# ScalarE casts the feed-forward weights' high parts, and TensorE multiplies ones at five waits of the state-space stage

### What is the reference?

```
# A: Taylor block with a gated feed-forward of width 1248
x = norm(x + approx(x) + (silu(x @ Wg.T) * (x @ Wu.T)) @ Wd.T)
# B: gated feed-forward of width 1376, each of the three products with a rank-16 addition
x = norm(x + lora(silu(lora(x, w1)) * lora(x, w3), w2))
# state space: projection, convolution over time, chunked scan over 128 heads, gate, group norm
x = norm(x + out_proj(groupnorm(ssd(silu(conv(x @ Wxbc.T)), dt) * silu(x @ Wgate.T))))
# D: feed-forward with ternary weights
x = norm(x + bitlinear(silu(bitlinear(x, g)) * bitlinear(x, u), d))
```

### What does the change do?

In the two feed-forward stages ScalarE makes w_hi in place of VectorE, from the ring's fifth tile to the second x tile of the state space: behind its silu of a tile it casts up to three tiles ahead in the ring, behind its hid_hi up to four. VectorE still subtracts w_lo, and waits for the cast; it now subtracts the fourth tile ahead before hid_lo, and not behind it. TensorE multiplies ones (6 to 8 times) ahead of five waits of the state-space halves 0, 1, 2 and 4, into bank 0.

```diff
--- before.py
+++ after.py
@@ -279,6 +279,8 @@
 
         def total_of(part):
             return bank[3][:, D - 4 + part.start:D - 4 + part.stop]
+
+        SPLIT_A_FROM, SPLIT_A_TO = SPLIT_RING, nth["x", 1]
 
         def threshold_of(i):
             return i % 2 if i < S13 else 2
@@ -455,6 +457,8 @@
 
             def high():
                 n = split_order[split[0]]
+                if split[0] == SPLIT_A_TO + 1:
+                    v.wait_ge(S.split_hi, split[0])
                 wait_split(v, split[0])
                 v.tensor_copy(split_tile(w_hi, *n), wtile(*n)).then_inc(S.split_hi, 1)
                 split[0] += 1
@@ -463,7 +467,10 @@
 
                 while split[0] <= k:
                     n = split_order[split[0]]
-                    high()
+                    if SPLIT_A_FROM <= split[0] <= SPLIT_A_TO:
+                        split[0] += 1
+                    else:
+                        high()
                     v.wait_ge(S.split_hi, split[0])
                     v.tensor_tensor(split_tile(w_lo, *n), wtile(*n), f32(split_tile(w_hi, *n)), ALU.subtract)\
                      .then_inc(S.split_lo, 1)
@@ -487,8 +494,8 @@
                     at = nth[kind + "13", n] + SPLIT_RING
                     split_upto(min(at - 1, end))
                     hidden(base + n)
+                    split_upto(min(at, end))
                     hidden_low(base + n)
-                    split_upto(min(at, end))
                     next(aside, None)
 
             def hidden_low(m):
@@ -888,6 +895,16 @@
                 c = LORA_HALVES[n % 2]
                 a.activation(lora_right[LR * (n // 2):LR * (n // 2 + 1), c], lora_raw[:, c], ACT.Copy).then_inc(S.lora_hi, 1)
 
+            split = [SPLIT_A_FROM]
+
+            def high_upto(last):
+
+                while split[0] <= min(last, SPLIT_A_TO):
+                    if split[0] == SPLIT_A_FROM:
+                        a.wait_ge(S.split_hi, SPLIT_A_FROM)
+                    high(split[0])
+                    split[0] += 1
+
             turned(0)
             a.wait_ge(S.par_in, 16)
             a.activation(fact[:, :], pc("disc", 0, ORDERS), ACT.Exp, scale=-1.0).then_inc(S.fact_done, 1)
@@ -895,7 +912,9 @@
             a.activation(up_s[:, :], bank[7][:, 0:N], ACT.Copy).then_inc(S.up_copied, 1)
             for m in range(A_TILES):
                 silu(m)
+                high_upto(nth["A13", m] + SPLIT_RING - 1)
                 hidden_high(m)
+                high_upto(min(nth["A13", m] + SPLIT_RING, nth["B13", 1]))
                 if m >= STREAM_FIRST:
                     load_upto(min(m - STREAM_FIRST, STREAM - 1))
                 if m == LORA_AT:
@@ -915,16 +934,20 @@
             for t in range(2):
                 root(t, t)
             turned(1)
+            high_upto(nth["B13", 0] + SPLIT_RING - 1)
             a.wait_ge(S.low_mm, 1)
             a.activation(low[0:L3, :], bank[6][0:L3, 0:N], ACT.Copy, scale=LORA_SCALE).then_inc(S.low_hi, 1)
             for m in range(A_TILES, A_TILES + B_TILES):
                 silu(m)
+                high_upto(min(nth["B13", m - A_TILES] + SPLIT_RING - 1, nth["x", 0]))
                 hidden_high(m)
+                high_upto(min(nth["B13", m - A_TILES] + SPLIT_RING, nth["x", 0]))
                 for i in abs_beside(m):
                     sizes(i)
                     load_after("size", [i])
             a.wait_ge(S.low2_mm, 1)
             a.activation(low2[0:L3, :], bank[6][0:L3, 0:N], ACT.Copy, scale=LORA_SCALE).then_inc(S.low2_hi, 1)
+            high_upto(nth["x", 1])
             for t in range(2):
                 root(2 + t, t)
             turned(2)
@@ -1097,10 +1120,10 @@
 
         @block.tensor
         def _(pe):
-            def keep_awake(n):
+            def keep_awake(n, to=bank[7]):
 
                 for _ in range(n):
-                    pe.matmul(bank[7][:, 0:P], ones[:, :], ones[:, :], start=True, stop=True)
+                    pe.matmul(to[:, 0:P], ones[:, :], ones[:, :], start=True, stop=True)
 
             def turn_x(s):
 
@@ -1341,6 +1364,7 @@
                 if 1 <= q <= HALVES:
                     if q == 1:
                         cb_products(0)
+                        keep_awake(7, bank[0])
                         pe.wait_ge(S.dt_t_done, 3)
                     cs_rows(q - 1)
                     turn_half(q - 1)
@@ -1361,10 +1385,13 @@
                         bc_products(q // 2 + 1)
                     x_products(q, 1)
                 if q == 0:
+                    keep_awake(8, bank[0])
                     pe.wait_ge(S.dt_v, 6)
                     for i, t in enumerate((past_w[:, :], dts[:, OWN], cs[:, OWN])):
                         mm = pe.transpose(bank[7][:, P * i:P * (i + 1)], t, ident)
                     mm.then_inc(S.dt_turned, 1)
+                if q in (2, 4):
+                    keep_awake(8, bank[0])
                 if 2 <= q <= HALVES:
                     y_products(q - 2)
                 if q % 2 and q >= 5:
@@ -1373,6 +1400,8 @@
                     if q < HALVES and q % 2 == 0:
                         pe.wait_ge(S.cb_done, q + 2)
                     elif q < HALVES and q // 2 + 1 < GROUPS:
+                        if q == 1:
+                            keep_awake(6, bank[0])
                         pe.wait_ge(S.bc_conv, 6 * (q // 2 + 1) + 6)
                     else:
                         pe.wait_ge(S.g_silu, q - 1)
```

### What does the profiler show before the change?

The page is one execution under the profiler, slowest core; times in us unless marked ns, Lnnn a source line. Parts: engine busy times, 40 slices in busy tenths (PEclk is TensorE's granted clock), DMA queues, the critical chain, the costliest instruction groups (busy, mean ns, idle before and its releaser), DMA issues.

```text
span 517.0 us, 8604 instructions; the slowest of 8 cores (500.8 to 517.0 us)
## 1 busy us (share of the span) xinstructions
PE 476.0 (92%) x3197; PEld 400.5 (77%) x3197; DVE 373.0 (72%) x693; ACT 322.8 (62%) x544; POOL 233.3 (45%) x134
## 2 busy tenths in 40 slices
PE   7999698999977889989899999999998989989995
PEld 7988546999977779979787888879787767635893
DVE  3889836757868766686979869698977868855324
ACT  1213443324456997998888988879795895733422
POOL 0100000000030667778678878778795684770020
PEclk9999989999998897979999999999999997989898
DMA  7888995589852675786787896879769664472000
GB/s 221 241 258 264 234 260 179 145 237 243 249 162 91 201 210 160 207 199 165 206 264 220 260 264 194 255 215 288 222 171 256 213 231 165 162 263 104 1 3 20
DMA packets 32824, 102.17 MB, mean 198 GB/s; under 512 B 3744, under 2 KB 3872, under 8 KB 32752
## 3 DMA queue, kind: packets, MB, share of 16 engines
q1 hardware_dynamic: 21312, 75.08, 46.9%
q10 hardware_dynamic: 11296, 25.89, 19.3%
q0 software_dynamic: 176, 0.67, 0.6%
HBM read 101.27 MB, written 0.26 MB: 196 GB/s over the span
## 4 chain that ended last, share of the span: by engine, by line
PE 40%; DVE 22%; DMA 14%; ACT 8%; issue 7%; POOL 7%; ACTq 0%; SPq 0%; DVEq 0%; POOLq 0%
DMA raw_ring<-w_x 6%; PE bank L83 6%; PE bank L84 5%; PE bank L85 5%; DVE w_lo L468 5%; PE bank L1325 5%; PE bank L1410 4%; PE bank L1305 4%; DMA raw_ring<-w_B 4%; POOL w_lo L386 3%; DVE w_hi L459 3%; PE bank L1215 3%; DVE x_conv_and_silu L646 2%; DMA raw_ring<-w_gate 2%; PE bank L1301 2%
## 5 line engine op out<-in xcount | busy, mean ns | idle before, releaser
L386 POOL TENSOR_TENSOR w_lo<-raw_ring,w_hi 128x1024 fp32r<-128x1024 f32 x62 | 154.1, 2505 | 198.7 <-DVE w_hi L459 126.9
L83 PE MATMUL bank<-x_turned_hi,w_hi 128*128 128x256 f32 x436 | 125.9, 289 | 3.2 <-DVE x_turned_lo L503 3.2
L84 PE MATMUL bank<-x_turned_lo,w_hi 128*128 128x256 f32 x436 | 124.0, 284 | 0.0
L85 PE MATMUL bank<-x_turned_hi,w_lo 128*128 128x256 f32 x436 | 123.9, 284 | 0.0
L646 DVE SCALAR_TENSOR_TENSOR x_conv_and_silu<-bank,par,x_conv_and_silu 128x255 f32<-128x255 f32 (+2 forms) x192 | 77.4, 473 | 17.6 <-ACT x_conv_and_silu L966 17.6
L83 PEld LDWEIGHTS bank<-x_turned_hi,w_hi 128*128 128x128 f32 x436 | 84.0, 193 | 4.9 <-DVE x_turned_lo L503 3.8
L84 PEld LDWEIGHTS bank<-x_turned_lo,w_hi 128*128 128x128 f32 x436 | 84.2, 193 | 1.1 <-issue 0.2
L85 PEld LDWEIGHTS bank<-x_turned_hi,w_lo 128*128 128x128 f32 x436 | 84.1, 193 | 0.0
L846 ACT ACTIVATE w_hi<-raw_ring 128x1024 fp32r<-128x1024 f32 x60 | 62.0, 1052 | 20.7 <-DMA raw_ring<-w_x 17.3
L1325 PE MATMUL bank<-whole_ring,y_turned 128*128 128x512 f32 x128 | 58.8, 607 | 0.0
L596 DVE SCALAR_TENSOR_TENSOR ternary<-stream,thr,above 128x1024 fp8e4<-128x1024 f32 x24 | 34.4, 1459 | 28.3 <-ACT above L884 28.2
(11 more groups left out here) (178 smaller groups left out, 936.8 us busy)
## 6 DMA issues: line engine op xcount, KB each, us to landing
stream<-w_D ACTq DMA_DIRECT2D x48, 512.0 KB, 5.9
raw_ring<-w_x SPq DMA_DIRECT2D x32, 512.0 KB, 5.3
raw_ring<-w_gate SPq DMA_DIRECT2D x32, 512.0 KB, 8.3
whole_ring<-w_out SPq DMA_DIRECT2D x32, 512.0 KB, 8.5
raw_ring<-w_B SPq DMA_DIRECT2D x17, 512.0 KB, 6.3
raw_ring<-w_A SPq DMA_DIRECT2D x15, 512.0 KB, 5.7
whole_ring<-w_bc SPq DMA_DIRECT2D x8, 512.0 KB, 6.8
whole_ring<-w_fuse SPq DMA_DIRECT2D x4, 512.0 KB, 7.0
```

Source lines behind the costliest of these rows:

```text
L83: pe.matmul(out, lh, rh, start=start, stop=False)
L84: pe.matmul(out, lh, rl, start=False, stop=False)
L85: return pe.matmul(out, ll, rh, start=False, stop=stop)
L386: g.tensor_tensor(split_tile(w_lo, *n), wtile(*n), f32(split_tile(w_hi, *n)), ALU.subtract)\
```

### How fast was the old version?

| | |
|---|---|
| times of 3 runs | 516.82, 521.11, 521.93 us (median 521.11) |
| the profiled execution | 519.28 us; span 517.0 us on its slowest core (2) |
| spans of the 8 cores | 500.8 to 517.0 us |
| mean granted TensorE clock | 0.957 (core 2) to 0.983 (cores 1 and 7) |
| busy share | TensorE 92%, VectorE 72%, ScalarE 62%, GpSimd 45% |
| chain that ended last | TensorE 40%, VectorE 22%, DMA 14%, ScalarE 8% |

### What was expected?

The prediction took TensorE to bound both feed-forward stages. It summed 521 + 4 (waits in A) + 7.5 (waits in B) + 6 (clock drops) - 7 (ones) = 531 us, range 511 to 547.

### What happened to the run time?

New time over old: 1.0235, so slower.

The changed kernel takes 530.96 us (median of 4 runs, 528.86 to 536.15) against 520.55 us beside it, a ratio of 1.0235 (95% interval 1.0187 to 1.0284): 2.4% slower. The spans of the eight cores are 514.9 to 534.2 us in the profiled execution.

What follows compares the result with a forecast made beforehand.

Steps and rivals of the forecast that it cites:

- The main cause: Stages A and B: ScalarE's casts stand behind silu, so hid_lo of odd tiles from 3 comes late; slower by over 1%: 0.65.
- Price of a cast: Path to hid_lo in stages A and B: each cast on ScalarE was put at 1.05 us.
- Waits in A and B: TensorE waits about 2.1 us in A (three tiles), 1.6 in B (four), about 1 at B's last: +4 and +7.5 us.
- The path to hid_lo: Stages A and B, odd tiles: from the end of the tile's products to hid_lo, 6.1 us, with semaphore hops about 6.5.
- Clock behind the waits: Behind TensorE's long waits the clock can drop, one such stretch having lost 3.4 us; 6 us added for a few drops.
- The ones: First state-space halves: ones cover TensorE's waits, a clock drop or two on the slowest core vanishes; about -7 us.
- The sum: Whole kernel: 521 + 4 + 7.5 + 6 - 7 = 531 us.
- The other outcome: Casts early enough: stage A's waits of about 3 us and state-space drops go, 508 us; faster by over 1%: 0.22.

### Why the time came out as predicted, though two of its terms were too large

**The main cause, right.** The forecast was that the casts would make the kernel slower in spite of unloading VectorE, because hid_lo of odd tiles would come late. That is what happened. ScalarE works in order; behind the silu of an odd tile it casts two weight tiles, one ahead of hid_hi and one behind it, and VectorE subtracts both ahead of hid_lo. This is the chain of waits of the changed kernel in stage B on core 6 (start us, length us, what; pieces under 0.1 us are left out):

```profile
123.88 0.13 PE bank L85
124.14 0.17 issue
124.32 1.06 ACT w_hi L853
125.40 1.23 DVE w_lo L475
126.62 0.35 DVE bank L515
127.02 0.26 issue
127.28 1.06 ACT w_hi L853
128.37 1.23 DVE w_lo L475
129.59 0.35 DVE hid_lo L503
129.94 0.14 issue
130.07 0.45 PE bank L1199 x2
```

The products of tile 5 end at 124.0. Cast 1.06, subtraction 1.23, product 0.35, then hid_hi (the chain books it partly under "issue", 0.26), cast 1.06, subtraction 1.23, hid_lo 0.35: TensorE starts down of that tile at 130.07, 6.1 us after its products, and had 4.7 us of other work. It waits 1.34 us. Four of these steps, the two casts and the two subtractions, are work for weight tiles three and four places ahead, and each of the two swaps that follow takes one cast and one subtraction off the path. The proof is in the order: with hid_lo put back ahead of the later subtraction stage B took 66.4 us, and with the earlier cast put ahead of the silu 65.5 us, against 71.5 in the changed kernel and 63.8 before. The kernel with hid_lo put back took 513.14 and 515.14 us in two runs; the one with the cast ahead of the silu had a ratio to the kernel before of 0.9968, in place of 1.0235. Every cast was still on ScalarE in both.

The Trainium skill, page "PSUM — Partial Sum Buffer", section "Engine vs sequencer instructions", says that ScalarE's queue is a strict FIFO. The trace agrees: the first cast of this tile starts at 124.32 us, right behind its silu at 124.03, though the weight tile could have been cast before: with that cast put ahead of the silu, one of stage B started at 114.57 us and the silu behind it at 115.53 (core 2).

**Price of a cast, right.** It was taken as 1.05 us on ScalarE, from casts of the state space; those of the changed kernel average 1046 ns, against 0.71 us on VectorE. For an operation of this kind the Trainium skill, page "VectorE: DVE Perf Modes", in its section "The TRN2 errata — SBUF-src ops pay a fixed extra latency per instruction", gives ScalarE 224 cycles and one per element at 1.2 GHz; for 1024 elements that makes an estimate of 1.04 us, and the trace agrees.

**Waits in A and B, about right.** The forecast was +4 us in A and +7.5 us in B. Measured, as means over the cores: +5.1 us (5.8 to 10.9) and +6.8 us (0 to 6.8). The path to hid_lo was put at 6.5 us, 0.4 of it for hops between engines; 6.1 were measured. In A one tile was missed: the wait of tile 1 (2.4 us), which stands in the backlog of two casts behind tile 0 as well. The waits of tiles 3, 5 and 7 are 1.81 us each in A, forecast 2.1, and 1.34 us in B, forecast 1.6. The fourth wait that was forecast for B at 1.6 us was 0.37, and the one at its last tile 2.45 where 1 was forecast, so part of the match is luck.

**Clock behind the waits, sized too high.** 6 us were added for drops of the clock; the time at 1.2 GHz up to the end of stage B rose by 7.2 us as a mean of the cores, which costs half of that, 3.6 us. Of the 24 waits of 1.81 us on the eight cores 7 were followed by a drop, of the 24 of 1.34 us none; the last wait of B, 2.45 us, was followed by one on every core.

**The ones, sized much too high.** They were to win 7 us, by covering waits of TensorE in the first state-space halves so that its clock would not drop there. Without them the same kernel took 532.8 us, so they won about 2, less than the two intervals can tell apart; alone in the kernel before they gave 515.1 us, a ratio of 0.9974 whose interval holds 1. The step that failed is that a drop of the clock at those waits costs TensorE time that sets the end. The ones did cut the time at 1.2 GHz, from 13.6 to 4.7 us between the start of the state space and its first output product, which is 4.5 us of TensorE's time; the stretch became 0.9 us shorter. (In the changed kernel without the ones it had 14.5 us at 1.2 GHz and the length of before.) At first TensorE is not what sets the pace there: up to the wait for the decays in half 2 the stretch took 43.0 us before, 43.0 in the changed kernel without the ones and 43.9 with them, though the time at 1.2 GHz in it was 6.0, 6.5 and 0.4 us. With the ones alone in the kernel before it took 44.4 us. Why it is longer with the ones was not tried. The timeline of TensorE in the changed kernel, core 6, at that wait:

```profile
205.97 1.95 PE L1126 MATMUL bank<-ones 128*128 128x128 f32 x16
210.27 1.54 PE L1324 MATMUL bank<-x_past,cb 128*128 128x512 f32 x2 [2.36 <-issue]
```

and of ScalarE, same core and time:

```profile
205.28 2.00 ACT L853 ACTIVATE w_hi<-raw_ring 128x1024 fp32r<-128x1024 f32 x2 [0.52 <-ACT stream L877]
207.19 1.00 ACT L989 ACTIVATE x_conv_and_silu<-bank,par 128x256 f32<-128x256 f32 x2
208.09 1.05 ACT L853 ACTIVATE w_hi<-raw_ring 128x1024 fp32r<-128x1024 f32 x1
209.04 1.13 ACT L1012 ACTIVATE hid<-bank,cs_t 128x128 f32<-128x128 f32 x4
```

TensorE has done its ones at 207.9 and waits another 2.36 us, until ScalarE, after three casts and two taps, has made the four pieces of the decays (209.04 to 210.2). The profile names no releaser for this wait ("issue"); the code waits there for these pieces among others, and they are the last to be done. Where much of the wait is left behind the ones the clock drops all the same: the stretch from 210 to 214 us ran at a mean of 0.60. The same drop stands at this place on five of the eight cores, those with 1.54 to 2.36 us left. The gain that remains lies behind it: from the same wait two halves later to the first output product the stretch took 30.1 us before, 28.6 in the changed kernel without the ones and 27.1 with them.

**The sum.** 521 + 17.5 - 7 = 531 us was forecast, and 530.96 us measured. As means of the eight cores A and B grew by 15.6 us, the first state-space halves shrank by 0.9 and the rest of the state space by 2.0, and the span grew by 12.9, from 509.7 to 522.6; the median time grew by 10.4, and the difference lies in which core is the slowest and in the spread of the runs. Two terms that were too large, one on each side, partly cancelled, so that the forecast is right to a tenth is luck: the four runs alone lie 7 us apart. The other outcome that was named, that stage A's waits go and the kernel ends at 508 us, did not come, not even with the order mended: A then took 72.0 to 72.3 us against 72.0 before.

### What carries over to other kernels?

Moving an operation to an idle engine moves it into that engine's fixed order: look at what stands ahead of it and what will now stand behind it, not at the two engines' loads. Work for later tiles belongs ahead of a wait for the current tile's products, and behind the operation that releases the engine that sets the pace. Filling a wait with idle products can raise the clock and still win next to nothing, as here, where TensorE then waits for another engine: ask first who sets the pace of the stretch.

### What did the runs show of the hardware that was not expected?

Windows of core 6 of the changed kernel (length; busy time of TensorE, its weight loads, VectorE, ScalarE, GpSimd; clock; DMA share and GB/s):

```profile
core 6: us, PE busy (x) PEld busy (x) DVE busy (x) ACT busy (x) POOL busy (x), PEclk, DMA share, GB/s
43.50:46.90 3.40, 3.40 (x17) 3.30 (x16) 2.20 (x4) 1.13 (x2) 0.00 (x0) 0.51 0.97 304
64.80:68.20 3.40, 3.34 (x22) 3.11 (x23) 1.97 (x4) 2.77 (x5) 0.00 (x0) 1.00 0.91 193
100.00:120.00 20.00, 18.67 (x137) 17.46 (x136) 9.35 (x14) 10.82 (x20) 0.00 (x0) 1.00 0.65 174
210.00:214.00 4.00, 3.73 (x14) 3.00 (x15) 1.48 (x6) 3.97 (x7) 3.40 (x2) 0.60 0.80 243
```

Waits of the same length do not always have the same effect on the clock. Behind the 1.81 us wait that ended at 42.22 us the clock fell to half (0.51 from 43.5 to 46.9); behind one of 1.81 us that ended at 64.86 it stayed at 1.00. From 100 to 120 us, with a wait of 1.33 us inside, it stayed at 1.00 too.

Taking 32 casts of 0.71 us off VectorE won nothing in stage A: with the order mended it is as long as before. The casts left VectorE but not the chain of waits. On core 2 VectorE's busy time in A fell from 55.4 us before to 45.8 in the kernel with the cast ahead of the silu, but it then waited 15.7 us for casts; and the chain that ended last spends 12.8% of the stage in ScalarE's casts, where it spent 12.1% in VectorE's. What A would take with the casts off the chain was not tried.
